# Eight-core perceiver block: the filling products, the first key tiles and the image keys are arranged anew

## The edit

- The five and seven products of zeros around the first two LoRA products become eleven ahead of both.
- The five products of a key tile get the order hi/hi, hi/lo, lo/hi on the first 128 rows of the context dimension, then the two of the rest. For tiles 0 and 1 the first three are issued for both tiles, then three products of zeros, then the last two for both. Tile 3 is divided in the same way around the transposes of `xn`.
- LoRA product k1 goes to bank 6 instead of bank 1.
- VectorE splits the first half of Wk in three parts (chunk 0 and chunk 1 of columns 0 to 255, then both of columns 256 to 511), and takes `rest_low` before the merge of k1. The statistics of x come before the merge of q0 and the normalisation behind it.
- The value tiles' five products get the order hi, hi, hi, lo, lo of the weight, with the waits to match; value tile 4 waits for the low part only at its fourth product.
- The image keys are four plain transposes of both chunks (64 rows into 64 columns); a VectorE reduction adds the chunks and writes `kipa`. The matrix `pick`, its two copies and ScalarE's copy go.

Cut to its core:

```diff
@@ -233,7 +232,7 @@
         k_bank, v_bank, s_bank, pt_bank, pv_bank, turn = bank[0], bank[1], bank[2:4], bank[4], bank[5], bank[6:8]
         s_view = [a[:].rearrange("p (b j) -> p b j", b=TB) for a in s_bank]
         wo_bank = [bank[7], bank[1]]
-        lora_bank = dict(zip(MERGES, (bank[n] for n in (0, 1, 2, 3, 4, 5, 4, 5, 6, 7, 6, 7, 0, 1, 6, 7))))
+        lora_bank = dict(zip(MERGES, (bank[n] for n in (0, 6, 2, 3, 4, 5, 4, 5, 6, 7, 6, 7, 0, 1, 6, 7))))
         ipa_bank, kipa_bank = [bank[2], bank[7]], [bank[3], bank[6]]
 
         t6, t7 = turn
...
                 dve.wait_ge(S["ctx_in0"], 16)
                 dve.tensor_scalar(alpha[:], alpha_in, 1.0 / RANK, None, ALU.mult).then_inc(S["alpha_ready"], 1)
 
-            def first_norm():
+            def first_statistics():
 
                 dve.wait_ge(S["ld_x"], 16)
                 for t in range(TILES):
                     dve.bn_stats(stats[:, t, :], X[:, t]).then_inc(S["ln_stats"], 1)
                 variances(range(TILES), 0)
+
+            def first_norm():
+
                 dve.wait_ge(S["rstd_ready"], 1)
                 for t in range(TILES):
...
-                for a in range(2):
-                    rows = slice(a * IMAGE, (a + 1) * IMAGE)
-                    dve.tensor_copy(pick[rows], ident[rows, a * IMAGE:a * IMAGE + B * IPA]).then_inc(S["pick_ready"], 1)
+            def image_keys_sum(h):
+
+                dve.wait_ge(S["ipa_full"], 2 * h + 2)
+                src = kipa_bank[h][:, 0:G * 2 * IMAGE].rearrange("p (h k n) -> p h k n", h=G, k=2)
+                dve.tensor_reduce(kipa[:, G * h:G * h + G, :], src[:, :, :, 0:B * IPA].rearrange("p h k n -> p h n k"), AX.X, ALU.add).then_inc(S["kipa_ready"], 1)
 
             def image_sum(h):
 
-                dve.wait_ge(S["ipa_done"], 3 * h + 2)
+                dve.wait_ge(S["ipa_done"], 2 * h + 2)
                 rows, cols = slice(2 * IMAGE, 3 * IMAGE), slice(h * HALF, (h + 1) * HALF)
                 dve.tensor_tensor(image[rows, cols], ipa_bank[h][rows], image[rows, cols], ALU.add).then_inc(S["image_ready"], 1)
 
-            def first_keys_low():
-
-                dve.wait_ge(S["wk_hi_ready"], 2)
-                for cols in (slice(0, P), slice(P, HALF)):
-                    dve.tensor_tensor(wk_lo[:, :, cols], a_wk[:, 0, :, cols], wk_hi[:, :, cols].bitcast(F32), ALU.subtract).then_inc(S["wk_split"], 1)
+            def first_keys_low(chunks, cols):
+
+                dve.wait_ge(S["wk_hi_ready"], chunks.stop)
+                dve.tensor_tensor(wk_lo[:, chunks, cols], a_wk[:, 0, chunks, cols], wk_hi[:, chunks, cols].bitcast(F32),
+                                  ALU.subtract).then_inc(S["wk_split"], 1)
 
             def keys_low(h):
 
...
@@ -1002,18 +994,21 @@
             ctx_high(0)
             merge("k", 0)
             rest_high(0)
+            first_keys_low(slice(0, 1), slice(0, 2 * P))
+            rest_low(0)
             merge("k", 1)
-            rest_low(0)
-            first_keys_low()
+            first_keys_low(slice(1, 2), slice(0, 2 * P))
+            first_keys_low(slice(0, 2), slice(2 * P, HALF))
+            first_statistics()
+            merge("q", 0)
             first_norm()
-            merge("q", 0)
             merge("q", 1)
             xnT_copy()
             merge("v", 0)
             merge("v", 1)
             values_low()
-            image_pick()
             image_sum(0)
+            image_keys_sum(0)
             merge("v", 2)
             merge("v", 3)
             merge("k", 2)
@@ -1050,6 +1045,7 @@
                     ctx_high(1)
                     rest_high(1)
                     rest_low(1)
+                    image_keys_sum(1)
                     weight_units(0)
                     image_sum(1)
                 if i == 3:
...
@@ -1162,14 +1158,13 @@
 
             def image_keys(h):
 
-                pe.wait_ge(S["ipa_done"], 3 * h + 1)
-                pe.wait_ge(S["pick_ready"], 2)
+                pe.wait_ge(S["ipa_done"], 2 * h + 1)
                 if h == 1:
 
                     pe.wait_ge(S["q_done"], 2)
                 for p in range(G):
-                    m = pe.matmul(kipa_bank[h][:, p * B * IPA:(p + 1) * B * IPA], image[0:2 * IMAGE, h * HALF + p * P:h * HALF + (p + 1) * P],
-                                  pick[:], start=True, stop=True)
+                    m = pe.transpose(kipa_bank[h][:, p * 2 * IMAGE:(p + 1) * 2 * IMAGE], image[0:2 * IMAGE, h * HALF + p * P:h * HALF + (p + 1) * P],
+                                     ident[0:2 * IMAGE, 0:2 * IMAGE])
                 m.then_inc(S["ipa_full"], 1)
 
             def queries(n):
...
@@ -1189,11 +1184,13 @@
                         m = pe.matmul(turn[0][:, p * P:(p + 1) * P], a_wq[:, g, k, p * P:(p + 1) * P], xnT[:, t, k, :], start=(k == 0), stop=(k == DK - 1))
                 m.then_inc(S["q_full"], 1)
 
-            def keys(i):
+            def keys(i, parts=range(5)):
                 t, h, n, p = group(i)
+                if i == 2:
+                    pe.wait_ge(S["wk_split"], 3)
                 if i == G:
 
-                    pe.wait_ge(S["wk_split"], 2 * n + 2)
+                    pe.wait_ge(S["wk_split"], 2 * n + 3)
                     pe.wait_ge(S["v_done"], G + 1)
                 if h == 0 and t == 1:
                     pe.wait_ge(S["ctx_lo_ready"], t + 1)
@@ -1204,30 +1201,32 @@
 
                     pe.wait_ge(S["lora_merged"], nth("o", 0))
                 cols = slice(h * P, (h + 1) * P)
-                parts = ((wk_hi[:, 0, cols], ctx_hi[t]), (wk_hi[:, 0, cols], ctx_lo[t]), (wk_hi[:, 1, cols], ctx_re[t]),
-                         (wk_lo[:, 0, cols], ctx_hi[t]), (wk_lo[:, 1, cols], ctx_re[t]))
-                if i == 1:
-                    pe.wait_ge(S["wk_split"], 2)
-                for k, (w, c) in enumerate(parts):
+                terms = ((wk_hi[:, 0, cols], ctx_hi[t]), (wk_hi[:, 0, cols], ctx_lo[t]), (wk_lo[:, 0, cols], ctx_hi[t]),
+                         (wk_hi[:, 1, cols], ctx_re[t]), (wk_lo[:, 1, cols], ctx_re[t]))
+                for k in parts:
                     if i == 0 and k == 0:
                         pe.wait_ge(S["ctx_hi_ready"], 1)
                         pe.wait_ge(S["wk_hi_ready"], 1)
                     if i == 0 and k == 1:
                         pe.wait_ge(S["ctx_lo_ready"], 1)
                     if i == 0 and k == 2:
+                        pe.wait_ge(S["wk_split"], 1)
+                    if i == 0 and k == 3:
                         pe.wait_ge(S["ctx_split"], 1)
                         pe.wait_ge(S["wk_hi_ready"], 2)
-                    if i == 0 and k == 3:
-                        pe.wait_ge(S["wk_split"], 1)
-                    m = pe.matmul(key_bank(i)[:], w, c[:], start=(k == 0), stop=(k == len(parts) - 1))
-                m.then_inc(S["k_full"], 1)
+                    if i == 0 and k == 4:
+                        pe.wait_ge(S["wk_split"], 2)
+                    w, c = terms[k]
+                    m = pe.matmul(key_bank(i)[:], w, c[:], start=(k == 0), stop=(k == len(terms) - 1))
+                if k == len(terms) - 1:
+                    m.then_inc(S["k_full"], 1)
 
             def values(j):
                 n, tile = j // G, j % G
                 t = n // GROUPS
                 if j == G:
 
-                    pe.wait_ge(S["wv_split"], n + 2)
+                    pe.wait_ge(S["wv_hi_ready"], 4)
                 pe.wait_ge(S["ctx_lo_ready"], t + 1)
                 pe.wait_ge(S["ctx_split"], t + 1)
...
@@ -1239,13 +1238,15 @@
 
                     pe.wait_ge(S["lora_merged"], nth("o", 1))
                 at, cols = slice(tile * P, (tile + 1) * P), half_of(n)
-                parts = ((ctx_hi[t], wv_hi[:, 0, cols]), (ctx_hi[t], wv_lo[:, 0, cols]), (ctx_lo[t], wv_hi[:, 0, cols]),
-                         (ctx_re[t], wv_hi[:, 1, cols]), (ctx_re[t], wv_lo[:, 1, cols]))
+                parts = ((ctx_hi[t], wv_hi[:, 0, cols]), (ctx_lo[t], wv_hi[:, 0, cols]), (ctx_re[t], wv_hi[:, 1, cols]),
+                         (ctx_hi[t], wv_lo[:, 0, cols]), (ctx_re[t], wv_lo[:, 1, cols]))
                 for k, (c, w) in enumerate(parts):
-                    if j == 0 and k in (0, 3):
-                        pe.wait_ge(S["wv_hi_ready"], 1 + k // 3)
-                    if j == 0 and k in (1, 4):
-                        pe.wait_ge(S["wv_split"], 1 + k // 4)
+                    if j == 0 and k in (0, 2):
+                        pe.wait_ge(S["wv_hi_ready"], 1 + k // 2)
+                    if j == 0 and k in (3, 4):
+                        pe.wait_ge(S["wv_split"], k - 2)
+                    if j == G and k == 3:
+                        pe.wait_ge(S["wv_split"], n + 2)
                     m = pe.matmul(value_bank(j)[:], c[:, at], w, start=(k == 0), stop=(k == len(parts) - 1))
                 m.then_inc(S["v_full"], 1)
 
...
@@ -1517,19 +1518,22 @@
 
             pe.wait_ge(S["ones_c"], 1)
             pe.wait_ge(S["fcrow_zero"], 1)
-            keep_busy(5, pv_bank)
```

(43 more changed lines are left out.)

## The computation

```python
# x: (32, 64, 256), ctx: (32, 256, 192); 16 heads of 64, LoRA rank 32
h   = layernorm(x)
q   = h @ Wq + h @ q_down @ q_up * alpha / 32
k   = ctx[:, :252] @ Wk + ctx[:, :252] @ k_down @ k_up * alpha / 32
v   = ctx[:, :252] @ Wv + ctx[:, :252] @ v_down @ v_up * alpha / 32
out = attention(q, k, v) + attention(q, ctx[:, 252:] @ Wk_ipa, ctx[:, 252:] @ Wv_ipa)   # 4 image tokens
x   = x + out @ Wo + bo + LoRA of out
x   = x + causal self-attention of layernorm(x) with relative bias
x   = x + feed-forward of layernorm(x), inputs and weights rounded in blocks of 32
```

## Baseline

| | |
|---|---|
| time, median of 3 runs | 154.62 us (154.39 to 154.69) |
| the profiled execution's own time | 154.76 us |
| its span, slowest core | 153.0 us (all cores 151.5 to 153.0) |
| granted TensorE clock, mean of each core | 0.998 to 1.000 |
| TensorE busy | 147.2 us (96% of the span), 1381 instructions |
| VectorE busy | 107.9 us (71%) |
| ScalarE busy | 75.0 us (49%) |
| GpSimd busy | 26.5 us (17%) |
| DMA | 17.67 MB, mean 116 GB/s |

### One profiled run, no edit

One profiled execution on the slowest core, in us unless ns is written; L12 is line 12 of the kernel. 1 busy time (PEld: TensorE's weight loads), 2 busy tenths in 40 slices (PEclk: granted clock), 3 DMA queues, 4 the chain that ended last, 5 costly groups with the idle time before them and its releaser, 6 DMA issues.

```text
span 153.0 us, 3593 instructions; the slowest of 8 cores (151.5 to 153.0 us)
## 1 busy us (share of the span) xinstructions
PE 147.2 (96%) x1381; PEld 108.2 (71%) x1382; DVE 107.9 (71%) x291; ACT 75.0 (49%) x187; POOL 26.5 (17%) x42
## 2 busy tenths in 40 slices
PE   4999999999999999999999999999999999999993
PEld 1344785568678779786888778899648985778492
DVE  0157853998959599599998885872617977981882
ACT  3013265976919429485176471561134074355661
POOL 4301000630320032080600410000420041010100
DMA  4899999889700048980000004303400340000001
GB/s 104 157 308 296 220 300 256 181 297 261 284 4 0 1 114 231 304 345 13 4 6 0 0 4 132 148 14 129 138 2 4 147 132 4 0 6 0 4 0 69
DMA packets 5303, 17.67 MB, mean 116 GB/s; under 512 B 1243, under 2 KB 1507, under 8 KB 4198
## 3 DMA queue, kind: packets, MB, share of 16 engines
q1 hardware_dynamic: 5286, 17.44, 38.9%
HBM read 16.06 MB, written 1.32 MB: 114 GB/s over the span
## 4 chain that ended last, share of the span: by engine, by line
PE 73%; issue 10%; DVE 7%; DMA 5%; ACT 1%; SPq 1%; POOL 0%; POOLq 0%; ACTq 0%
PE bank L1249 13%; PE bank L1222 12%; PE bank L1300 6%; PE bank L1281 5%; PE bank L1268 5%; DMA a_wk<-in_Wk 5%; PE bank L1189 5%; PE bank L1368 5%; PE bank L1308 5%; PE bank L1395 2%; PE bank L1140 2%; PE bank L1138 1%; PE bank L1465 1%; PE bank L1472 1%; PE bank L1409 1%
## 5 line engine op out<-in xcount | busy, mean ns | idle before, releaser
L529 ACT ACTIVATE pT<-bank 128x512 f32<-128x512 f32 x16 | 9.5, 597 | 14.8 <-PE bank L1281 14.8
L523 ACT ACTIVATE pr<-bank,negmax 128x252 f32<-128x252 f32 x32 | 14.7, 467 | 0.0
L430 POOL TENSOR_TENSOR w_q<-w_raw,w_unit 128x1024 bf16<-128x1024 f32 x4 | 7.7, 1931 | 32.5 <-DVE pr L828 32.5
L507 ACT ACTIVATE v<-bank 128x512 f32<-128x512 f32 (+1 forms) x16 | 9.5, 596 | 7.4 <-PE bank L1249 4.3
L498 ACT ACTIVATE kT<-bank 128x504 f32<-128x504 f32 x16 | 9.5, 592 | 6.4 <-PE bank L1222 6.3
L812 DVE TENSOR_REDUCE negmax<-bank 128x2 f32<-128x504 f32 x16 | 10.7, 671 | 0.0
L827 DVE TENSOR_SCALAR pr<-pr,rinv 128x252 f32<-128x252 f32 x32 | 9.8, 348 | 0.6
L1281 PE MATMUL bank<-ident,pr 128*128 128x128 f32 x64 | 10.0, 279 | 0.0
L1300 PEld LDWEIGHTS bank<-pT,v 128*64 128x64 f32 x256 | 8.1, 138 | 2.6 <-issue 2.2
L446 POOL TENSOR_TENSOR rstd<-var,minus_half 128x1 f32<-128x1 f32 (+1 forms) x4 | 2.4, 612 | 43.4 <-DVE var L694 34.1
L1281 PEld LDWEIGHTS bank<-ident,pr 128*128 128x128 f32 x64 | 7.3, 140 | 3.7 <-issue 2.3
(11 more groups left out here) (170 smaller groups left out, 348.7 us busy)
## 6 DMA issues: line engine op xcount, KB each, us to landing
w_ipa<-in_W_ipa SPq DMA_DIRECT2D x2, 768.0 KB, 16.7
a_wq<-in_Wq SPq DMA_DIRECT2D x2, 512.0 KB, 13.1
a_wv<-in_Wv SPq DMA_DIRECT2D x2, 512.0 KB, 12.4
a_wo<-in_Wo SPq DMA_DIRECT2D x1, 1024.0 KB, 6.9
w_raw<-in_w_fc SPq DMA_DIRECT2D x1, 1024.0 KB, 7.3
w_raw<-in_w_proj SPq DMA_DIRECT2D x1, 1024.0 KB, 10.0
b_wq<-in_b_Wq SPq DMA_DIRECT2D x1, 1024.0 KB, 8.8
b_wk<-in_b_Wk SPq DMA_DIRECT2D x1, 1024.0 KB, 11.6
```

The costliest lines, as they stand in the source:

```text
L523: m = act.activation(pr[q][:, b, 0:ORG], s_view[q][:, b, 0:ORG], ACT.Exp, bias=negmax[q][:, 0, b:b + 1], accum_out=sums[q][:, 0, b:b + 1])
```

## Forecast, written ahead of the run

TensorE, without a gap from 13.4 us and started by the chain from Wk's landing, was taken to bound the kernel; about 1.0 us at the first transposes plus 0.5 in the second image half, less 0.2, gave 153.3 us (152.5 to 154.3).

## On the chip

About level: a run takes 0.4% more time than it did.

| | before | after |
|---|---|---|
| time, median of 20 runs each | 154.55 us | 154.95 us (154.40 to 156.37) |
| ratio after / before | | 1.004 (95% interval 1.0021 to 1.0058) |
| the profiled execution's own time | 154.76 us | 155.75 us |
| its span, slowest core | 153.0 us | 153.9 us |
| its fastest core | 151.5 us | 151.5 us |

The change makes the kernel slower by 0.4 us; 1.3 us less was forecast. The 20 times after lie in two groups: 12 from 154.40 to 155.06, whose slowest core has a mean granted clock of 0.989, and 8 from 155.61 to 156.37, in seven of which the slowest core has a clock of 1.000 and a span of 153.8 to 154.0 us (in the eighth it is 0.978 and 154.6 us). The medians of the two groups are 154.67 and 155.69 us.

A forecast was written before the change was run, and what follows sets the result against it.

The forecast's parts named there:

- the wait which it was to fill: Before key tile 1: Wk's second piece lands at 10.56 us, is merged, rounded and split; six of ten key products run meanwhile.
- What bounds key tile 1: Front of the kernel: the chain from Wk's landing holds tile 1 until 13.44 us; its end moves from 14.86 to near 13.9.
- strongest way to the other side: TensorE's clock falls back before 10.3 us; early stage loses 1.3 us against 1.1 won, 154.8 us; slower by over 0.2%: 0.10.
- The order behind the key tiles: Behind the key tiles: VectorE's statistics come later, so transposes of xn and queries keep only about 0.75 us of 1 us.
- The image keys: At both uses on TensorE: four transposes take about 0.45 us instead of 0.99, so 0.55 goes twice; not all arrives.

## Looking back

### Why the prediction was wrong

The change was forecast to win 1.3 us (153.3 us) and lost 0.4 (154.95 us against 154.55, ratio 1.004). The main cause is that the wait which it was to fill was there on one core only. On the seven others TensorE's own queue bound the first key products, part of it at half pace, and the change makes that queue longer in two ways.

The first is the three products of zeros between the key products. With the other fillers back at five and seven, the cores at full clock (a mean granted clock of at least 0.998) have a median span of 152.8 us with the three and 152.2 us without them, where the kernel before has 152.25 and the image keys alone 151.95. The three thus take back more than the image keys give.

The second is that with all eleven products of zeros in front a core can be late. TensorE has afterwards only LoRA products of 32 rows and a wait until the first weight is rounded. On most cores (133 of 160 core spans, at a mean granted clock of 0.989) the clock rises early and falls back to half for some 3 us, just where the key products run; these end at a median of 152.6 us, hardly later than the 152.4 of the kernel before in its profiled execution. On some the clock does not rise before about 14.6 us, and those end at 153.8 to 154.0 us. The kernel's time is that of the slowest of eight cores: the eight executions with such a core, or with one at 154.6 us and a mean clock of 0.978, took 155.61 us or more, the other twelve a median of 154.67. With five products in front and seven behind, all else of the change kept, the clock rises once, and in one series the kernel took 155.2 us where the whole change took 155.65. That is from five and six executions, and in another series moving the fillers alone in the kernel before changed nothing clear of noise (156.64 us against 156.56), so the late cores are shown and the size of what they cost is not.

Step by step:

- **What bounds key tile 1.** The prediction took the chain from Wk's landing by merge and split as what key tile 1 waits for. That was so on the one core whose chain was read, the slowest. On the seven others the ten key products followed each other with no wait, in 2.32 to 3.53 us (3.00 on core 0, behind fillers that ended at 11.21 us). Products that are issued ahead of a wait bring nothing where no wait is. This is the step that failed: the key tiles were to end about 1 us earlier and ended 0.94 us later on the slowest core (15.80 against 14.86), where the chain now held nothing but TensorE's own queue from 2.10 us on.
- **The three products of zeros between the key products** were given no price. At half pace they take 1.31 us of TensorE's own queue. Where the clock rises once, leaving them out saved 0.85 us (155.36 against 156.21 us). With eleven in front, leaving them out made most cores about 0.55 us faster (151.95 us against 152.5) and yet the kernel 0.5 us slower (156.14 against 155.65), since on one or two cores of each execution the clock then stayed down for longer.
- **The clock.** The prediction named a fall of the clock between the LoRA products and 10.3 us as its strongest way to the other side, at 154.8 us and a small chance. That is what the traces show on most cores, but the closeness of 154.8 to what was measured is in part luck: the cores whose clock fell were hardly slower for it, and what sets the longer times, cores that are late without any fall, was not foreseen. The Trainium skill, TensorE: Matmul & The Clock Gate, What's actually happening, says that the point of the rise depends on where the kernel's first products fall in the chip's own count of activity, and so differs from run to run; the traces agree that it differs, with a rise between 10.8 and 13.6 us on the cores of one execution of the kernel before, and with two groups of times 1.0 us apart after. The 500 ns to either side that the Trainium skill gives there are less than this spread of 2.8 us.
- **The order behind the key tiles.** The prediction had the queries keep 0.75 us of 1 us. Measured, the new order costs 0.36 us in itself: the transposes of xn start 3.03 us behind the first LoRA product of q, where it was 2.35, since three products of key tile 3 (0.70 us) now stand ahead of them. The two left behind them no longer cover VectorE's copy of the transposed `xn`, and the queries start at 20.14 us, about 0.5 us after these two. Whether the normalisation, now behind the merge of q, would have delayed the transposes without the three was not tried.
- **The image keys.** Their size on TensorE was right (0.39 us for four transposes where eight passes took 0.99). The forecast took some 0.5 us at each use; alone they give 0.3 us (151.95 us against 152.25) to 0.5 us (28.99 against 29.47 us, from the first LoRA product of q to the third scores on one core each) on cores at full clock. At the first use nothing is left, because VectorE's merges start behind ScalarE's copies and 0.29 us of sum; the second gives 0.6 us, as forecast. With the image keys alone changed the kernel took 155.46 us against 156.56.

The forecast was thus lost in the front: with the fillers back at five and seven and none between, which leaves the image keys and the split key tiles, the kernel took 155.36 us against 156.56, no different from the image keys alone. What stays open is why the image keys are worth more (0.85 us) on cores whose clock dips to 0.81 between 20 and 38 us, and why the changed kernel dips less often than the kernel before.

### What to carry to other kernels

- Read the chain on several cores before pricing a wait away: here the slowest core alone had the wait, and the other seven were bound by TensorE's own queue, much of it at half pace and the products of zeros a part of it.
- A filler is no free instruction: in front of work that is ready it can cost its whole length, 0.43 us per 512 columns at 1.2 GHz. Here the fillers kept the clock up where they stood right ahead of the dense part; light products (32 rows) behind them did not.
- With several cores the time is that of the unluckiest clock. Eleven fillers in front gave a median span of 152.5 us where five and seven gave 153.0, but about one core in eighteen was 1 us late, and the kernel was no faster for it.
- Where a dip of the clock comes and goes with the kernel, a ratio of whole times mixes it with the work. Compare cores that are free of it: 156.21 us against 156.56 looked like a gain, and at full clock it was 152.8 against 152.25.

### What the runs showed of the hardware

- The granted clock fell though TensorE was never idle for long: after the rise during the fillers it had about 0.8 us of fillers, 1.98 us of LoRA products and 0.8 us of waiting on core 3, and read 0.50 from 9 us on.
- The page's mean clock reads 1.00 for the stretch ahead of the first fall, at either pace: core 6 after has 1.000 with every product up to 14 us at 0.43 us. The cores with 1.000 are both the fastest (17 spans from 150.7 to 151.3 us) and nearly the slowest (eight from 153.8 to 154.0 us) of the 20 runs after. Those at 150.7 to 151.3 us are presumably cores whose clock rose and did not fall; none of them was profiled.
- The rise differs by up to 2.8 us between cores of one launch that do the same work. In the kernel before, the core where it came first started its first LoRA product of q at 13.35 us and the one where it came last at 14.66, and the ends of their spans lie about as far apart (151.5 and 152.9 us).
- With the image keys alone changed, cores 4 and 5 read a granted clock of 0.81 from 22 to 36 us in the profiled execution, while cores 6 and 7 of the same die stayed at 1.00 with the same program.
